# Transposed tail tiles of the attention weights: copied from PSUM by DVE in place of ACT

## The chip, the cores and the metric

The kernel runs on one core of one Trainium2 chip. The metric is the device time of one execution in microseconds. The engines are PE (matrix products), DVE (vector), ACT (scalar, activation functions), POOL (the general engine, here elementwise work) and SP (which issues DMAs).

## What is computed

One layer on x of shape (1, 512, 64, 64): a normalisation over the channels, attention with relative position bias over 4096 positions in 4 heads of 128, a residual, and then a layer in which each token is multiplied with one of eight 512x512 matrices, chosen by its first normalised feature. The attention, which the change is in:

```python
sim = jnp.einsum('bhid,bhjd->bhij', q, k)
sim = sim + rel_pos_bias(q, rel_height, rel_width)
attn = jax.nn.softmax(sim, axis=-1)
out = jnp.einsum('bhij,bhjd->bhid', attn, v)
```

## The kernel before

Three stages follow each other: `project` (q, k, v and the relative products, up to about 365 us), `attend` (to about 1858 us) and `bin_experts`. Products of fp32 quality are made of three fp16 or fp32r products of a high and a low half (`split_product`, lines 67 to 69). The change is in `attend`.

`attend` goes over 64 blocks: 4 heads times 16 blocks of 256 queries. A block has 8 steps; step s = (t, c) takes 128 queries (t of 0, 1) against 1024 keys (c of 0 to 3). Every engine runs its own list over the same steps, each with a lag, and semaphores tie the lists. In step s:

- PE makes the scores of step s into one of three PSUM pairs (`a_pair`, 128x1024 fp32), which it may do when DVE has finished the low half of step s - 7 there. In even steps it then turns the tails of steps s - 8 and s - 7 (`turn_tails`, L787), and then multiplies the weights of step s - 13 with V into `a_o` (`weigh`).
- POOL makes the position bias `a_pos` (L713).
- DVE makes the low half of step s - 6 (`low`, L900, out `a_r`), then the sum of scores and bias of step s with its running maximum (`bias`, L884, out `a_rows`, with an accumulator read `a_tops` behind it), and after steps 3 and 7 the maximum of the row (`maximum`, L892 and L894). Once in each block the addition of x (L922) comes after step 5, the denominators (L907, L909) after step 6, and the statistics (L931) after step 7.
- ACT makes the exponential of step s - 5 (`exponent`, L832), for which the sum of step s - 1 must be done, and the high fp16 half of the same step (`high`, L842).
- SP issues the DMA transposes of `a_r` into `a_p`, one per step, when both halves are there.

A step has 8 key tiles of 128. Seven are transposed by DMA, the eighth, the tail, by PE: `turn_tails` writes the high and low halves of the tails of two steps, four tiles of 128x128 fp16, into `a_turn` in PSUM, and a copy brings them to `a_p_tail` in SBUF (128x512 fp16). `weigh` reads them there. PE may turn the next tails when this copy is done, `TAIL_LAG` is 8 steps. Before the change the copy is ACT's (`copy_tails`, L852).

In odd blocks SP also stores the last result and loads the bias and q of a later group of two blocks; at the first block of a head the new keys and values come in.

Of the kernel before, what the change touches and what calls it, by code (L numbers as in the profile page):

```python
# [7 lines left out]
P = 128  # L8
# [20 lines left out]
CPT = T // CH  # L29
# [12 lines left out]
ACT = mybir.ActivationFunctionType  # L42
# [485 lines left out]
def attend(nc, sem, q_dram, k_dram, v_dram, rel_dram, x_t, h1_dram, stats, first, mv, ident, scales, k_sb, q_sb,  # L528
# [4 lines left out]
    STEPS = TPQ * CPT  # L533
# [8 lines left out]
    TAIL_LAG = 8  # L542
    PAIRS_PER_BLOCK = STEPS // 2
    FIRST_LAG, FIRST_STEP = 3, 3

    with ExitStack() as ctx:
        def sb(name, shape, dt=F32):
            return ctx.enter_context(nc.sbuf_tensor(name, shape, dt))
# [6 lines left out]
        p_tail = [sb(f"a_p_tail{i}", [P, CPT, 2, QB], F16) for i in range(2)]  # L555
# [14 lines left out]
        tail_ps = turn_ps[:, QB:].bitcast(F16)  # L570
# [14 lines left out]
        tail_turned = sem("a_tail_turned")  # L585
        tail_copied = sem("a_tail_copied")
        weighed = sem("a_weighed")
# [13 lines left out]
        def weights_of(like, s):  # L601

            return pair_ps[(like * STEPS + s + CPT) % PAIRS]
# [8 lines left out]
        def behind(n, like, s, lag):  # L612

            back, step = divmod(s - lag, STEPS)
            if not 0 <= like + back < NBLK:
                return None
            return n + back, like + back, step

        def all_blocks(eng, one):


            for n in range(NBLK + 2):
                one(n, n, n // LAP)

        with nc.Block() as block:
# [194 lines left out]
            @block.scalar  # L820
            def _(act):
                act.activation(ident_half[:, :], ident[:, :], ACT.Copy).then_inc(ident_ready, 1)

                def exponent(n, like, s):
                    t, c = divmod(s, CPT)
                    if c == 0:
                        act.wait_ge(neg_done, n * TPQ + t + 1)
                    if like * STEPS + s + CPT < NBLK * STEPS:
                        act.wait_ge(biased, n * STEPS + s + CPT + 1 + BEHIND)
                    else:  # L830
                        act.wait_ge(lo_done, n * STEPS + s + CPT - PAIRS - CPT + 1)
                    act.activation(weights_of(like, s)[:, :], rows[s][:, :], ACT.Exp, bias=neg_top[:, t:t + 1],  # L832
                                   scale=scales[:, TRUE_LOGITS:TRUE_LOGITS + 1],
                                   accum_out=sums[like % 2][:, t, c:c + 1]).then_inc(exp_done, 1)

                def high(n, like, s):
                    t, c = divmod(s, CPT)
                    act.wait_ge(exp_done, n * STEPS + s + 1)
                    if t or like:
                        act.wait_ge(turned[c], 16 * (n * TPQ + t))  # L840
                        act.wait_ge(tail_turned, n * PAIRS_PER_BLOCK + (s - CPT) // 2 + 1)
                    act.activation(r_both[c][:, :, 0, :], weights_of(like, s)[:, :].rearrange("p (j k) -> p j k", k=P),  # L842
                                   ACT.Copy, scale=2.0 ** P_UP).then_inc(hi_done, 1)

                def copy_tails(n, like, s):

                    t, c = divmod(s, CPT)
                    own = slice(t * P, (t + 1) * P)
                    act.wait_ge(tail_turned, n * PAIRS_PER_BLOCK + s // 2 + 1)
                    if t == 0 and like >= 2:  # L850
                        act.wait_ge(weighed, (n - 2) * STEPS + 2 * (c + 2))
                    act.activation(p_tail[like % 2][:, c:c + 2, :, own].rearrange("p c s q -> p (c s) q"),  # L852
                                   tail_ps[:, :].rearrange("p (x q) -> p x q", q=P), ACT.Copy).then_inc(tail_copied, 1)

                def copy_out(n, like):
                    act.wait_ge(weighed, (n + 1) * STEPS)
                    if like >= 1:
                        act.wait_ge(o_turned, n)
                    act.activation(o_t[:, :], o_ps[:, 0:QB], ACT.Copy,
                                   scale=scales[:, TRUE_VALUES:TRUE_VALUES + 1]).then_inc(o_copied, 1)  # L860

                def one(n, like, lap):
                    for s in range(STEPS):
                        if s == COPY_STEP and like >= 2:
                            copy_out(n - 2, like - 2)
                        late = behind(n, like, s, EXP_LAG)
                        if late:
                            exponent(*late)
                        tails = behind(n, like, s, TAIL_LAG)
                        if tails and s % 2 == 0:  # L870
                            copy_tails(*tails)
                        if late:
                            high(*late)

                all_blocks(act, one)

            @block.vector
            def _(dve):
                def bias(n, like, s):
                    t, c = divmod(s, CPT)  # L880
                    dve.wait_ge(pos_done, n * STEPS + s + 1)
                    dve.wait_ge(scored, n * STEPS + s + 1)
                    own_wait(dve, passed)
                    dve.tensor_tensor_reduce(  # L884
                        rows[s][:, :], score_of(like, s)[:, :], pos[c][:, :],
                        1.0, -3.0e38, ALU.add, ALU.max, tops[:, t, c:c + 1]) \
                       .then_inc(biased, 1)

                def maximum(n, t):
                    dve.wait_ge(biased, n * STEPS + (t + 1) * CPT + BEHIND)  # L890

                    dve.tensor_reduce(top[:, t:t + 1], tops[:, t, :], AX.X, ALU.max).then_inc(top_done, 1)  # L892
                    dve.wait_ge(top_done, n * TPQ + t + 1)
                    dve.tensor_scalar(neg_top[:, t:t + 1], top[:, t:t + 1], scales[:, TRUE_LOGITS:TRUE_LOGITS + 1], -1.0,  # L894
                                      ALU.mult, ALU.mult).then_inc(neg_done, 1)

                def low(n, like, s):
                    c = s % CPT
                    dve.wait_ge(hi_done, n * STEPS + s + 1)
                    dve.scalar_tensor_tensor(out=r_both[c][:, :, 1, :],  # L900
                                             in0=weights_of(like, s)[:, :].rearrange("p (j k) -> p j k", k=P),
                                             scalar=2.0 ** P_UP, in1=r_both[c][:, :, 0, :],
                                             op0=ALU.mult, op1=ALU.subtract).then_inc(lo_done, 1)

                def denominators(n, like):
                    dve.wait_ge(exp_done, (n + 1) * STEPS)
                    dve.tensor_reduce(total[:, :], sums[like % 2][:, :, :], AX.X, ALU.add).then_inc(total_done, 1)  # L907
                    dve.wait_ge(total_done, n + 1)
                    dve.reciprocal(inv[:, :], total[:, :]).then_inc(inv_done, 1)  # L909
# [17 lines left out]
                def statistics(n, like):  # L927
                    dve.wait_ge(o_done, n + 1)
                    own_wait(dve, passed)
                    for t in range(TPQ):  # L930
                        dve.bn_stats(stats[:, bass.ds(n * TPQ + t, 1), :].rearrange("p t s -> p (t s)"),  # L931
                                     o_out[:, tile_of(like, t), :]).then_inc(seen, 1)

                def one(n, like, lap):
                    for s in range(STEPS):
                        late = behind(n, like, s, LOW_LAG)
                        if late:
                            low(*late)
                        if like < NBLK:
                            bias(n, like, s)  # L940
                            if s % CPT == CPT - 1:
                                maximum(n, s // CPT)
                        if s == ADD_STEP and like >= 2:
                            add_input(n - 2, like - 2)
                        if s == SEE_STEP and like >= 2:
                            statistics(n - 2, like - 2)
                        if s == SUM_STEP and 1 <= like <= NBLK:
                            denominators(n - 1, like - 1)
                    if like == NBLK:
                        dve.wait_ge(seen, (NBLK - 1) * TPQ)  # L950
                        for t in range(JT - TPB):
                            merge_heads(dve, stats, mv, t, merged)
# [454 lines left out]
```

## Time and profile before

| | us |
|---|---|
| median of 3 runs | 2064.02 (2058.85 to 2070.46) |
| profiled execution | 2063.11 |
| its span, first to last instruction | 2061.3 |
| PE busy | 1903.4 |
| DVE busy | 1612.0 |
| ACT busy | 1483.7 |
| POOL busy | 1091.7 |

Busy times are sums over the whole span. In `project` and `bin_experts` DVE and ACT are idle for much of the time, so shares of the span say little about `attend`; windows that span whole blocks do.

### The profile page before, as it was taken

Reading aid. Unit: us, or ns where it says so; the run is one execution under the profiler, and the core shown is the slowest. Engines: PE = TensorE matmul, PEld = TensorE weight load, DVE = VectorE, ACT = ScalarE, POOL = GpSimd, SP = SyncE. Lnnn points to the kernel's source line nnn. Section 1 sums busy time; section 2 is a strip of 40 time slices with the busy share of each in tenths; the row PEclk is TensorE's granted clock in tenths of the full one; section 3 lists DMA queues with packets and bytes.
Section 4 is the critical chain, followed back from the end, with each engine's and each line's share of the span. In section 5 each row is a group of like instructions: output and inputs, shape, how many; then the busy total and the mean of one; then the engine's idle time right before and its main releaser. Section 6 shows DMA issues by size and latency. Waiting matters only on the chain. (4 is left out here: it accounts for less than half of the span.)

```text
span 2061.3 us, 37590 instructions
## 1 busy us (share of the span) xinstructions
PE 1903.4 (92%) x12708; PEld 1353.1 (66%) x12709; DVE 1612.0 (78%) x2737; ACT 1483.7 (72%) x2084; POOL 1091.7 (53%) x675
## 2 busy tenths in 40 slices
PE   4999999799999989999998999999899999981997
PEld 3777777366666655666665566666566666661776
DVE  5443442799999978999998899999889999977664
ACT  3333333698999978989998799999889999973111
POOL 1000000866666655766666566666566666624454
PEclk9999999899999999999999999999999999995999
DMA  4445545899999999999999999999999999996343
GB/s 154 151 137 160 166 148 164 177 181 192 188 187 188 192 213 187 191 182 194 187 187 218 200 184 185 189 189 191 211 211 187 186 187 190 188 169 189 112 144 97
DMA packets 1090341, 368.70 MB, mean 179 GB/s; under 512 B 979070, under 2 KB 1069694, under 8 KB 1090176
## 3 DMA queue, kind: packets, MB, share of 16 engines
q1 hardware_dynamic: 1083776, 347.65, 85.5%
q0 software_dynamic: 6400, 18.92, 2.9%
q8 instruction: 94, 1.54, 0.3%
q14 instruction: 71, 0.58, 0.1%
HBM read 72.84 MB, written 60.85 MB: 65 GB/s over the span
## 5 line engine op out<-in xcount | busy, mean ns | idle before, releaser
L713 POOL TENSOR_TENSOR a_pos<-bias_by_column,bias_by_row 128x1024 f32<-128x1024 f32 x512 | 973.0, 1901 | 812.0 <-DVE a_tops L884 453.0
L900 DVE SCALAR_TENSOR_TENSOR a_r<-a_pair,a_r 128x1024 f16<-128x1024 f32 x512 | 624.5, 1220 | 94.2 <-ACT a_r L842 86.6
L884 DVE CUSTOM_DVE_ANT_0 a_rows<-a_pair,a_pos 128x1024 f32<-128x1024 f32 x512 | 624.9, 1220 | 49.7 <-PE a_pair L69 32.9
L832 ACT ACTIVATE a_pair<-a_rows,a_neg_top,scales 128x1024 f32<-128x1024 f32 x512 | 619.4, 1210 | 46.0 <-DVE a_tops L884 45.6
L842 ACT ACTIVATE a_r<-a_pair 128x1024 f16<-128x1024 f32 x512 | 522.6, 1021 | 49.3 <-issue 23.1
L67 PE MATMUL a_o<-a_p,a_v 128*128 128x256 f16 x1792 | 489.1, 273 | 35.7 <-DMA a_p<-a_r 35.6
L69 PE MATMUL a_o<-a_p,a_v 128*128 128x256 f16 x1792 | 489.3, 273 | 0.0
L68 PE MATMUL a_o<-a_p,a_v 128*128 128x256 f16 x1792 | 489.3, 273 | 0.0
L67 PE MATMUL a_pair<-k,q 128*128 128x512 f16 x1024 | 391.3, 382 | 27.9 <-DVE a_r L900 11.2
L68 PE MATMUL a_pair<-k,q 128*128 128x512 f16 x1024 | 391.1, 382 | 0.0
L69 PE MATMUL a_pair<-k,q 128*128 128x512 f16 x1024 | 390.9, 382 | 0.0
L67 PEld LDWEIGHTS a_o<-a_p,a_v 128*128 128x128 f16 x1792 | 175.4, 98 | 79.6 <-issue 42.6
L436 DVE SCALAR_TENSOR_TENSOR p_out<-p_bank,scales,p_out 128x512 f16<-128x512 f32 x96 | 72.0, 750 | 193.8 <-ACT p_out L359 193.8
L359 ACT ACTIVATE p_out<-p_bank,scales 128x512 f16<-128x512 f32 x96 | 66.0, 688 | 186.9 <-PE p_bank L69 186.9
L68 PEld LDWEIGHTS a_o<-a_p,a_v 128*128 128x128 f16 x1792 | 175.4, 98 | 37.3
L852 ACT ACTIVATE a_p_tail<-a_turn 128x512 f16<-128x512 f16 x256 | 152.0, 594 | 63.5 <-PE a_turn L787 52.4
L69 PEld LDWEIGHTS a_o<-a_p,a_v 128*128 128x128 f16 x1792 | 175.6, 98 | 20.6
L69 PEld LDWEIGHTS a_pair<-k,q 128*128 128x128 f16 x1024 | 100.8, 98 | 122.8 <-issue 3.5
L67 PEld LDWEIGHTS a_pair<-k,q 128*128 128x128 f16 x1024 | 100.6, 98 | 106.1 <-issue 16.1
L68 PEld LDWEIGHTS a_pair<-k,q 128*128 128x128 f16 x1024 | 100.8, 98 | 67.8 <-issue 1.9
L787 PEld LDWEIGHTS a_turn<-a_ident_half,a_r 128*128 128x128 f16 x1024 | 79.1, 98 | 64.2 <-DVE a_r L900 3.8
L1173 ACT ACTIVATE f_xfhi<-f_turn 128x512 fp32r<-128x512 f32 x40 | 24.0, 599 | 124.1 <-PE f_turn L1131 124.1
(154 smaller groups left out, 2371.3 us busy)
## 6 DMA issues: line engine op xcount, KB each, us to landing
rel_products<-p_rel SPq DMA_DIRECT2D x32, 512.0 KB, 3.1
p_x<-x_t SPq DMA_DIRECT2D x8, 1024.0 KB, 5.8
q_halves<-p_out SPq DMA_DIRECT2D x32, 256.0 KB, 2.6
k_halves<-p_out SPq DMA_DIRECT2D x32, 256.0 KB, 2.6
v_halves<-p_out SPq DMA_DIRECT2D x32, 256.0 KB, 2.3
q<-q_halves SPq DMA_DIRECT2D x32, 256.0 KB, 3.9
k<-k_halves SPq DMA_DIRECT2D x16, 512.0 KB, 5.1
a_v<-v_halves SPq DMA_DIRECT2D x16, 512.0 KB, 5.0
```

The costliest lines, as they stand in the source:

```text
L67: pe.matmul(out, w_lo, m_hi, start=first, stop=False)
L68: pe.matmul(out, w_hi, m_lo, start=False, stop=False)
L69: return pe.matmul(out, w_hi, m_hi, start=False, stop=last)
L359: act.activation(half_of(idx, 0), whole_of(idx), ACT.Copy, scale=scale_of(idx)).then_inc(hi_done, 1)
L436: dve.scalar_tensor_tensor(out=half_of(idx, 1), in0=whole_of(idx), scalar=scale_of(idx), in1=half_of(idx, 0), op0=ALU.mult, op1=ALU.subtra ...
L713: pool.tensor_tensor(pos[c][:, :].rearrange("p (x y) -> p x y", y=SIDE), lw[own][:, k, :].unsqueeze(1).to_broadcast([P, CH // SIDE, SIDE]) ...
L787: mm = pe.transpose(tail_ps[:, k * P:(k + 1) * P], r_both[c + i][:, BY_DMA, half, :], ident_half[:, :])
L832: act.activation(weights_of(like, s)[:, :], rows[s][:, :], ACT.Exp, bias=neg_top[:, t:t + 1], scale=scales[:, TRUE_LOGITS:TRUE_LOGITS + 1] ...
L842: act.activation(r_both[c][:, :, 0, :], weights_of(like, s)[:, :].rearrange("p (j k) -> p j k", k=P), ACT.Copy, scale=2.0 ** P_UP).then_in ...
L852: act.activation(p_tail[like % 2][:, c:c + 2, :, own].rearrange("p c s q -> p (c s) q"), tail_ps[:, :].rearrange("p (x q) -> p x q", q=P), ...
L884: dve.tensor_tensor_reduce(rows[s][:, :], score_of(like, s)[:, :], pos[c][:, :], 1.0, -3.0e38, ALU.add, ALU.max, tops[:, t, c:c + 1]) \
L900: dve.scalar_tensor_tensor(out=r_both[c][:, :, 1, :], in0=weights_of(like, s)[:, :].rearrange("p (j k) -> p j k", k=P), scalar=2.0 ** P_UP ...
```

## The change

The copy of the turned tails is made by DVE, as a `tensor_copy`, between the low half of its step and the sum with the bias. ACT, which made it between the exponential and the high half, makes it no more. The waits of the copy (for the turning, and in the first steps of a block for the products of two blocks before), the semaphore that it raises, and its place in the step's count (even steps, lag 8) are the same.

```diff
@@ ACT @@
-                def copy_tails(n, like, s):
-                    t, c = divmod(s, CPT)
-                    own = slice(t * P, (t + 1) * P)
-                    act.wait_ge(tail_turned, n * PAIRS_PER_BLOCK + s // 2 + 1)
-                    if t == 0 and like >= 2:
-                        act.wait_ge(weighed, (n - 2) * STEPS + 2 * (c + 2))
-                    act.activation(p_tail[like % 2][:, c:c + 2, :, own].rearrange("p c s q -> p (c s) q"),
-                                   tail_ps[:, :].rearrange("p (x q) -> p x q", q=P), ACT.Copy).then_inc(tail_copied, 1)
...
                         late = behind(n, like, s, EXP_LAG)
                         if late:
                             exponent(*late)
-                        tails = behind(n, like, s, TAIL_LAG)
-                        if tails and s % 2 == 0:
-                            copy_tails(*tails)
-                        if late:
                             high(*late)
@@ DVE @@
+                def copy_tails(n, like, s):
+                    t, c = divmod(s, CPT)
+                    own = slice(t * P, (t + 1) * P)
+                    dve.wait_ge(tail_turned, n * PAIRS_PER_BLOCK + s // 2 + 1)
+                    if t == 0 and like >= 2:
+                        dve.wait_ge(weighed, (n - 2) * STEPS + 2 * (c + 2))
+                    dve.tensor_copy(p_tail[like % 2][:, c:c + 2, :, own].rearrange("p c s q -> p (c s) q"),
+                                     tail_ps[:, :].rearrange("p (x q) -> p x q", q=P)).then_inc(tail_copied, 1)
...
                         late = behind(n, like, s, LOW_LAG)
                         if late:
                             low(*late)
+                        tails = behind(n, like, s, TAIL_LAG)
+                        if tails and s % 2 == 0:
+                            copy_tails(*tails)
                         if like < NBLK:
                             bias(n, like, s)
```

The order of DVE before, steps 4 to 6 of a block in the middle of `attend` (L900 is the low half, L884 the sum and its accumulator read, L922 the addition of x):

```order
L900 SCALAR_TENSOR_TENSOR a_r2<-a_pair0,a_r2 128x8x128
L884 ISA a_rows4,a_tops<-a_pair2,a_pos0 128x1024
L884 ISA a_tops 128x1
L900 SCALAR_TENSOR_TENSOR a_r3<-a_pair1,a_r3 128x8x128
L884 ISA a_rows5,a_tops<-a_pair0,a_pos1 128x1024
L884 ISA a_tops 128x1
L922 SCALAR_TENSOR_TENSOR a_o_out<-a_turn,a_inv,a_x_own 128x128 x2
L900 SCALAR_TENSOR_TENSOR a_r0<-a_pair2,a_r0 128x8x128
L884 ISA a_rows6,a_tops<-a_pair1,a_pos2 128x1024
L884 ISA a_tops 128x1
```

The same steps of DVE after (L886 is the low half, L870 the sum, L918 the addition of x):

```order
L886 SCALAR_TENSOR_TENSOR a_r2<-a_pair0,a_r2 128x8x128
L898 COPY a_p_tail0<-a_turn 128x4x128
L870 ISA a_rows4,a_tops<-a_pair2,a_pos0 128x1024
L870 ISA a_tops 128x1
L886 SCALAR_TENSOR_TENSOR a_r3<-a_pair1,a_r3 128x8x128
L870 ISA a_rows5,a_tops<-a_pair0,a_pos1 128x1024
L870 ISA a_tops 128x1
L918 SCALAR_TENSOR_TENSOR a_o_out<-a_turn,a_inv,a_x_own 128x128 x2
L886 SCALAR_TENSOR_TENSOR a_r0<-a_pair2,a_r0 128x8x128
L898 COPY a_p_tail0<-a_turn 128x4x128
L870 ISA a_rows6,a_tops<-a_pair1,a_pos2 128x1024
L870 ISA a_tops 128x1
```

A COPY stands behind every second low half, ahead of the sum of that step. The order of ACT before, at the end of a block (L832 exponential, L842 high half, L852 the copy, L859 the copy of the result):

```order
L832 ACTIVATE a_pair1,a_sums0<-a_rows5,a_neg_top,scales 128x1024
L852 ACTIVATE a_p_tail0<-a_turn 128x4x128
L842 ACTIVATE a_r1<-a_pair1 128x8x128
L832 ACTIVATE a_pair2,a_sums0<-a_rows6,a_neg_top,scales 128x1024
L842 ACTIVATE a_r2<-a_pair2 128x8x128
L832 ACTIVATE a_pair0,a_sums0<-a_rows7,a_neg_top,scales 128x1024
L852 ACTIVATE a_p_tail0<-a_turn 128x4x128
L842 ACTIVATE a_r3<-a_pair0 128x8x128
L859 ACTIVATE a_o_t<-a_o,scales 128x256
```

The same place of ACT after:

```order
L842 ACTIVATE a_r1<-a_pair1 128x8x128
L832 ACTIVATE a_pair2,a_sums0<-a_rows6,a_neg_top,scales 128x1024
L842 ACTIVATE a_r2<-a_pair2 128x8x128
L832 ACTIVATE a_pair0,a_sums0<-a_rows7,a_neg_top,scales 128x1024
L842 ACTIVATE a_r3<-a_pair0 128x8x128
L849 ACTIVATE a_o_t<-a_o,scales 128x256
```

The high half now follows its exponential directly in every step.

## Rows read from the trace of the kernel before

**Rows 1.** The page: span, and busy time of each engine.

```profile
span 2061.3 us, 37590 instructions
PE 1903.4 (92%) x12708; PEld 1353.1 (66%) x12709; DVE 1612.0 (78%) x2737; ACT 1483.7 (72%) x2084; POOL 1091.7 (53%) x675
```

**Rows 2.** Windows, all engines: us, busy (count) by engine, clock, DMA share, GB/s.

```profile
428.58:699.09 270.51, 264.54 (x1946) 182.44 (x1945) 249.63 (x409) 246.35 (x349) 184.05 (x109) 1.00 1.05 187
699.09:801.66 102.57, 91.38 (x650) 60.59 (x649) 83.50 (x137) 81.37 (x117) 61.35 (x37) 0.98 1.10 210
801.66:1071.40 269.74, 264.55 (x1946) 182.51 (x1945) 249.51 (x409) 246.78 (x349) 184.08 (x109) 1.00 1.03 186
1071.40:1173.72 102.32, 91.44 (x650) 60.71 (x649) 83.36 (x138) 81.86 (x117) 61.34 (x37) 0.98 1.12 209
1173.72:1442.65 268.93, 264.58 (x1946) 182.34 (x1945) 249.32 (x409) 246.07 (x349) 184.07 (x109) 1.00 1.03 188
1442.65:1543.65 101.00, 90.80 (x650) 60.84 (x649) 83.35 (x137) 81.95 (x117) 61.35 (x37) 0.98 1.12 211
1543.65:1812.40 268.75, 264.91 (x1950) 182.77 (x1948) 249.69 (x409) 246.91 (x350) 184.08 (x109) 1.00 1.05 187
1026.63:1048.58 21.95, 21.95 (x164) 15.22 (x163) 20.79 (x35) 20.61 (x30) 15.34 (x10) 1.00 1.07 194
1003.03:1026.62 23.59, 22.10 (x164) 15.21 (x163) 20.94 (x35) 20.59 (x30) 15.33 (x10) 1.00 1.02 177
```

**Rows 3.** Timeline of DVE in an odd block: start, us, operation, [idle before].

```profile
1026.64 1.22 DVE L884 CUSTOM_DVE_ANT_0 a_rows<-a_pair,a_pos 128x1024 f32<-128x1024 f32 x1
1027.78 0.08 DVE L884 DVE_READ_ACCUMULATOR2_ANT a_tops<- 128x1 f32 x1
1027.78 1.22 DVE L900 SCALAR_TENSOR_TENSOR a_r<-a_pair,a_r 128x1024 f16<-128x1024 f32 x1
1028.97 1.23 DVE L884 CUSTOM_DVE_ANT_0 a_rows<-a_pair,a_pos 128x1024 f32<-128x1024 f32 x1
...
1030.38 1.23 DVE L900 SCALAR_TENSOR_TENSOR a_r<-a_pair,a_r 128x1024 f16<-128x1024 f32 x1 [0.18 <-ACT a_r L842]
...
1033.20 1.23 DVE L900 SCALAR_TENSOR_TENSOR a_r<-a_pair,a_r 128x1024 f16<-128x1024 f32 x1 [0.40 <-ACT a_r L842]
...
1038.64 1.23 DVE L900 SCALAR_TENSOR_TENSOR a_r<-a_pair,a_r 128x1024 f16<-128x1024 f32 x1 [0.29 <-ACT a_r L842]
```

**Rows 4.** Timeline of ACT in the same block, around one copy.

```profile
1031.66 0.60 ACT L852 ACTIVATE a_p_tail<-a_turn 128x512 f16<-128x512 f16 x1
1032.15 1.02 ACT L842 ACTIVATE a_r<-a_pair 128x1024 f16<-128x1024 f32 x1
```

**Rows 5.** Timeline of PE: a stall in an even block; the turning before that copy.

```profile
1017.77 0.27 PE L67 MATMUL a_o<-a_p,a_v 128*128 128x256 f16 x1 [1.49 <-DMA a_p<-a_r]
...
1031.23 0.39 PE L787 MATMUL a_turn<-a_ident_half,a_r 128*128 128x128 f16 x4
```

**Rows 6.** Groups by line and shape (count | busy us, mean ns | idle), and waits.

```profile
L852 ACT ACTIVATE a_p_tail<-a_turn 128x512 f16<-128x512 f16 x256 | 152.0, 594 | 63.5 <-PE a_turn L787 52.4
L922 DVE SCALAR_TENSOR_TENSOR a_o_out<-a_turn,a_inv,a_x_own 128x128 f32<-128x128 f32 x128 | 38.7, 344 | 6.8 <-PE a_turn L801 6.8
...
L894 DVE TENSOR_SCALAR a_neg_top<-a_top,scales 128x1 f32<-128x1 f32 x128 | 27.4, 214 | 4.6
L431 DVE TENSOR_TENSOR p_xlo<-p_turn,p_xhi 128x512 fp32r<-128x512 f32 x32 | 21.6, 681 | 0.0
L892 DVE TENSOR_REDUCE a_top<-a_tops 128x1 f32<-128x4 f32 x128 | 20.1, 157 | 4.4
L425 DVE TENSOR_SCALAR p_xn<-p_x,p_mv,p_rstd 128x512 f32<-128x512 f32 x32 | 15.3, 542 | 0.3
L1221 DVE COPY f_upto<-f_count 128x256 f32<-128x256 f32 x1 | 0.4, 425 | 1.0 <-PE f_count L1155 1.0
...
DVE a_r L900 <- ACT a_r L842: 86.6, 214, 2.1
```

## The prediction

> **What bounds the kernel now.** I read the busy shares first, then windows of whole blocks, then one undisturbed block instruction by instruction on DVE, ACT and PE, then the waits. The page names PE: busy 1903 of 2061 us [rows 1]. The windows say how it binds. Four stretches of 12 blocks (270.51, 269.74, 268.93 and 268.75 us, 1077.93 in all) give 22.46 us a block, at a granted clock of 1.00; three stretches of 4 blocks where the head changes (305.89 us in all) give 25.5 us a block [rows 2]. The quiet blocks come in pairs. An odd one, 1026.63 to 1048.58, has PE busy for 21.95 of 21.95 us: PE alone sets it. The even one before it took 23.59 us, PE busy 22.10 [rows 2]; in it PE waits 1.49 us for a DMA transpose before a product with V [rows 5]. Over the four stretches PE is busy 1058.58 of 1077.93 us, so 19.35 us idle, 0.81 a pair. Pair: 2 x 22.46 = 44.92 us.
>
> What matters is how close the next engine stands. DVE is busy 20.79 of the 21.95 us, ACT 20.61 [rows 2]. So the copy moves from one nearly full engine to another nearly full one, and PE, the present bound, loses nothing: it turns the same tails as before.
>
> **DVE's own time in a block.** In the odd block three subtractions of the low halves wait for ACT: 0.18, 0.40 and 0.29 us [rows 3]. Where nothing waits, the accumulator read of 0.08 us runs under the next instruction (both begin at 1027.78); with a wait it lies open, three times. Own time: 21.95 - 0.87 - 0.25 = 20.83 us.
>
> **What the change adds: four copies on DVE in each block.** The trace has no DVE instruction that reads 16-bit data from PSUM, so the price is bounded. Below: the only COPY of DVE out of PSUM, 128x256 in 4-byte words, took 425 ns [rows 6]; it moves as many bytes per partition as the new one (512 elements of 2 bytes). Above: a subtraction of 128x512 elements out of PSUM took 681 ns [rows 6]: the same count of elements. I take the lower row, since it is the same operation with the same source memory and the same bytes, and since a one-source operation on 512 elements (542 ns [rows 6]) is already under the two-source one; both ends stay in the range. It could be below 425 only if an instruction's fixed part were smaller than there. Back to back, an instruction on DVE costs about 0.03 us less than its duration (1.22 us long, the next begins 1.19 us after it [rows 3]): 0.39 us a copy, or 0.65 at the upper end.
>
> The Trainium skill speaks to this choice (VectorE: DVE Perf Modes, Why PSUM operands drop a tier): a PSUM operand allows at most the mode that packs two 16-bit elements per cycle, never the double-port ones. The lower row agrees with that mode; no row here shows it. By the cycle table of the same page (120 cycles plus the elements over the mode's factor, at 0.96 GHz) the copy would be an estimated 0.39 us packed and 0.66 unpacked, so the sum would come out about the same by the page as by my rows.
>
> Four copies: 4 x 0.39 = 1.56. DVE's own time becomes 20.83 + 1.56 = 22.39 us, above PE's 21.95. **DVE becomes the bound.**
>
> **What the change takes away.** ACT loses four copies of 594 ns [rows 6]. In the order of ACT each stood between an exponential and the high half of the same step, so it lay on the way from DVE's sum with the bias through ACT back to DVE's low half: 3.74 us from the start of the sum to the start of the low half two steps on without a copy (1026.64 to 1030.38), 4.23 with one (1028.97 to 1033.20) [rows 3]; the copy itself began at 1031.66, right behind the end of PE's turning (1031.23 + 0.39) [rows 4, 5]. With the copy gone all these ways are 3.74 us. DVE's own work over the same distance is sum 1.14, low half 1.19, sum 1.14 = 3.47 us. From the sum of an odd step it has a new copy in between (3.86); from that of step 2 or 6 a maximum (0.16 + 0.21), from that of step 4 the addition of x (2 x 0.34) [rows 6]. All of these are over 3.74, so DVE still waits at one place, 0.27 us, after the sum of step 0. Of the 0.87 + 0.25 = 1.12 us of waiting 0.27 stays, and the copies put 1.56 where 1.12 was: block = 22.39 + 0.27 = 22.66 us, against 21.95.
>
> **The new wait.** The copy waits on DVE for PE's turning, which comes after the scores of the same step. Behind it in DVE's queue stand the sum with the bias, then the low half, whose end frees the PSUM pair for PE's next scores and starts SP's transposes. Before, the sum needed the scores alone. In the block at 1028.97 to 1033, low half from 1030.38 to 1031.61, turning over at 1031.62 [rows 3, 5]: the copy would have waited for 0.01 us. Once DVE is the slower of the two, PE comes earlier and this costs nothing. It costs something in the even block: behind PE's stall on the DMA, turning (0.39, in part under the end of the scores [rows 5]) and copy (0.39) lie between PE's scores and DVE's sum, and DVE's own way to that place is longer by a copy too, so at most 0.39 is left; I take 0.2. No DMA is moved, and SP and POOL keep their order; POOL was busy 15.34 of the 21.95 us [rows 2].
>
> **The sum.** The DMA stall (0.81 a pair) delays transposes that DVE's low halves start, so I carry it whole, with the 0.2 above: pair = 2 x 22.66 + 1.0 = 46.3 us, 1.4 more than 44.92. Twenty-four pairs: +34 us. The 12 blocks at the head changes wait for keys and have DVE idle for 55.7 of 305.9 us (busy 83.50, 83.36 and 83.35 [rows 2]); four copies each are 19 us of work, mostly in those holes: +4. The four blocks at the beginning and end: +2. The other stages don't change. Against the profiled execution (2063.1 us, its span 2061.3 [rows 1]), which lies 0.9 us under the median of the runs, 2063 + 40 = 2103; in terms of the median, 2104 us.
>
> **Rivals.**
> 1. The stalls absorb part of it: what DVE runs late, the DMAs run ahead, and the 1.0 us vanishes. Pair = 45.3, +0.4 x 24 = 10, with the rest +3: 2076 us. For it: the wait is 1.49 us in one even block [rows 5] and 0.81 on average, so small shifts move it. Against it: the transposes start from DVE's own low halves and so move with them.
> 2. The copy goes by elements: 0.65 us. Own time 20.83 + 2.60 + 0.27 = 23.70; pair 48.4, +3.5 x 24 = 84, head changes and ends +15: 2162 us.
> 3. Not slower: the copy is cheap enough for DVE to stay under the old pair. That asks 2 x (20.83 + 0.27) + 8c of at most 44.92, so c of at most 0.34 us, and the stall absorbed too; the deciding place is DVE between low half and sum. It gives 2063; at c = 0.28 the pair is 44.4, which is -12 us, and with 6 fewer at the head changes 2045. Against it: half as many elements took 425 ns.
> 4. The change doesn't do what it says: excluded by the order, where every second low half is followed by the COPY and ACT has none.
>
> **How the numbers follow.** Forecast (2088 to 2120) 0.60; rival 1 (2070 to 2088) 0.17; rival 2 0.12; rival 3 0.11, of which 0.04 under 2054. The likeliest gives 2104. Leaving out rival 3 alone keeps 0.88; the range 2073 to 2166 takes in both ends of the copy's price and a good part of rival 1, some 0.85. A measurement of this kernel can tell about 0.5%, 10 us, from no change. Faster by more: 0.04. Within: 0.07 of rival 3 and 0.03 of rival 1 = 0.10. Slower: 0.86.
>
> **What would show it.** In the changed profile: DVE's copy at 0.42 us (0.68: rival 2); no copy on ACT and ACT's busy time 152 us lower; DVE busy about 99% of an odd block and that block near 22.7 us, with PE busy for 21.95 of it; PE waiting for DVE's low halves before its scores, which it hardly does now; DVE's waits for ACT's high halves (86.6 us now [rows 6]) down to about 20; the pairs near 46.3 us. The prediction is wrong if odd blocks stay at 21.95 (DVE's own time overestimated), if DVE waits long for the turning (then the new wait, not the added work, is the cost), or if PE's granted clock falls in its new gaps.

## The result and the profile after

The changed kernel takes 2070.76 us (median of 17 runs), the kernel before beside it 2064.02: ratio 1.003, interval 1.002 to 1.004. That is slower by 6.7 us. The forecast was 2104 us, slower by 40, with a range from 2073: the sign was right, the size was wrong by a factor of six, and the time lies below the range. The profiled execution took 2071.67 us, its span 2069.9.

The page of the changed kernel, the lines that answer to [rows 1] and the new copy's group (count | busy us, mean ns | idle, its releaser):

```profile
span 2069.9 us, 37590 instructions
PE 1904.8 (92%) x12708; PEld 1353.2 (65%) x12709; DVE 1664.4 (80%) x2993; ACT 1382.4 (67%) x1828; POOL 1092.1 (53%) x675
...
L898 DVE COPY a_p_tail<-a_turn 128x512 f16<-128x512 f16 x256 | 106.8, 417 | 43.4 <-PE a_turn L787 43.3
```

The copy is 417 ns long, the lower bound of the prediction. But DVE's busy time grew by 52 us, not by 107. A copy adds only 0.33 us to DVE's queue, as shown below, so some 84 us in all. The rest went because fewer accumulator reads lie open and because short waits that had read as busy time closed (both under "DVE's own time" further down). The windows of the same blocks as in [rows 2] (engines in the same order), last an odd and an even block:

```profile
429.97:700.36 270.39, 264.39 (x1946) 182.39 (x1945) 259.09 (x457) 227.68 (x301) 184.12 (x108) 1.00 1.04 187
700.36:803.21 102.85, 92.30 (x650) 61.54 (x649) 87.09 (x153) 75.64 (x101) 61.36 (x36) 0.97 1.12 209
803.21:1073.67 270.46, 264.90 (x1946) 182.18 (x1945) 259.00 (x457) 227.31 (x301) 184.13 (x108) 1.00 1.05 186
1073.67:1176.23 102.56, 90.98 (x650) 60.85 (x649) 86.99 (x153) 75.64 (x101) 61.36 (x36) 0.98 1.11 207
1176.23:1448.62 272.39, 265.15 (x1946) 181.96 (x1945) 258.93 (x458) 226.84 (x301) 184.10 (x108) 1.00 1.03 186
1448.62:1551.50 102.88, 91.15 (x650) 60.85 (x649) 87.11 (x153) 75.65 (x101) 61.36 (x36) 0.98 1.09 209
1551.50:1820.52 269.02, 264.76 (x1948) 182.57 (x1947) 258.87 (x458) 227.51 (x301) 184.09 (x108) 1.00 1.03 187
938.90:960.86 21.96, 21.96 (x164) 15.25 (x163) 21.54 (x40) 19.00 (x26) 15.35 (x9) 1.00 1.12 173
915.81:938.90 23.09, 22.11 (x164) 15.17 (x163) 21.66 (x39) 18.99 (x26) 15.51 (x10) 1.00 0.95 190
```

The odd block still takes PE's 21.96 us, at full granted clock, with DVE busy 21.54 of them. PE is still the bound. DVE shows 0.4 us idle, but 0.32 of that is a wait for ACT, so its real room is smaller. The four quiet stretches make 1082.26 us, 4.3 more than before; the head changes 308.29, 2.4 more. So a pair of blocks is 45.09 us where the forecast had 46.3. The growth is uneven: the third stretch is 3.5 us longer (272.39 for 268.93 us), the other three together 0.9 us. These are single executions, and those of one kernel differ by more than that (2065.23 to 2074.34 us), so they don't say where the 6.7 us arise.

Why DVE fits is seen on its timeline in that odd block:

```profile
938.90 1.21 DVE L870 CUSTOM_DVE_ANT_0 a_rows<-a_pair,a_pos 128x1024 f32<-128x1024 f32 x1
940.04 0.08 DVE L870 DVE_READ_ACCUMULATOR2_ANT a_tops<- 128x1 f32 x1
940.04 1.22 DVE L886 SCALAR_TENSOR_TENSOR a_r<-a_pair,a_r 128x1024 f16<-128x1024 f32 x1
941.18 1.21 DVE L870 CUSTOM_DVE_ANT_0 a_rows<-a_pair,a_pos 128x1024 f32<-128x1024 f32 x1
942.32 0.08 DVE L870 DVE_READ_ACCUMULATOR2_ANT a_tops<- 128x1 f32 x1
942.64 1.23 DVE L886 SCALAR_TENSOR_TENSOR a_r<-a_pair,a_r 128x1024 f16<-128x1024 f32 x1 [0.24 <-ACT a_r L842]
943.78 0.42 DVE L898 COPY a_p_tail<-a_turn 128x512 f16<-128x512 f16 x1
944.11 1.22 DVE L870 CUSTOM_DVE_ANT_0 a_rows<-a_pair,a_pos 128x1024 f32<-128x1024 f32 x1
```

From a low half to the next instruction it is 1.14 us (940.04 to 941.18), not the 1.19 that I read in [rows 3]. From the copy to the sum it is 0.33 us (943.78 to 944.11), not 0.39. An instruction here holds DVE's queue for 0.08 us less than its duration when the next one has nothing to wait for. The one listed wait in the block is where the forecast put it, after the sum of step 0; the low half starts 0.32 us after the accumulator read.

Counted start to start, with the smallest distance of each kind, the block's queue holds 8 sums of 1.14, 8 low halves of 1.13, 4 copies of 0.33, and 2.06 us of small groups (two maxima 0.88, addition of x 0.52, denominators 0.27, statistics 0.39): 21.56 us before the parts are rounded. With the wait, 21.88. PE needs 21.95. (In the block shown the distances add up to 21.64: some are up to 0.05 us longer than the smallest of their kind. With the wait that is the block's 21.96, so the block follows PE and DVE is 0.08 us ahead of it.)

### The profile page after: what moved, and what is told of

It is laid out like the page before. It is cut to its first block and busy times, and to the rows that moved or that the text cites. A ratio compares the mean times of both kernels' runs of the same rounds, so it can differ in the third digit from the quotient of the medians.

```text
span 2069.9 us, 37590 instructions
## 1 busy us (share of the span) xinstructions
PE 1904.8 (92%) x12708; PEld 1353.2 (65%) x12709; DVE 1664.4 (80%) x2993; ACT 1382.4 (67%) x1828; POOL 1092.1 (53%) x675
## 5 line engine op out<-in xcount | busy, mean ns | idle before, releaser
L832 ACT ACTIVATE a_pair<-a_rows,a_neg_top,scales 128x1024 f32<-128x1024 f32 x512 | 617.8, 1207 | 173.3 <-DVE a_tops L870 163.1
L886 DVE SCALAR_TENSOR_TENSOR a_r<-a_pair,a_r 128x1024 f16<-128x1024 f32 x512 | 622.8, 1216 | 41.9 <-ACT a_r L842 41.4
L870 DVE CUSTOM_DVE_ANT_0 a_rows<-a_pair,a_pos 128x1024 f32<-128x1024 f32 x512 | 622.2, 1215 | 14.3 <-PE a_pair L69 7.0
L842 ACT ACTIVATE a_r<-a_pair 128x1024 f16<-128x1024 f32 x512 | 524.4, 1024 | 83.0 <-issue 46.5
L67 PE MATMUL a_o<-a_p,a_v 128*128 128x256 f16 x1792 | 490.0, 273 | 41.3 <-DMA a_p<-a_r 40.8
L898 DVE COPY a_p_tail<-a_turn 128x512 f16<-128x512 f16 x256 | 106.8, 417 | 43.4 <-PE a_turn L787 43.3
```

Source lines behind the costliest of these rows:

```text
L67: pe.matmul(out, w_lo, m_hi, start=first, stop=False)
L870: dve.tensor_tensor_reduce(rows[s][:, :], score_of(like, s)[:, :], pos[c][:, :], 1.0, -3.0e38, ALU.add, ALU.max, tops[:, t, c:c + 1]) \
L886: dve.scalar_tensor_tensor(out=r_both[c][:, :, 1, :], in0=weights_of(like, s)[:, :].rearrange("p (j k) -> p j k", k=P), scalar=2.0 ** P_UP ...
L898: dve.tensor_copy(p_tail[like % 2][:, c:c + 2, :, own].rearrange("p c s q -> p (c s) q"), tail_ps[:, :].rearrange("p (x q) -> p x q", q=P) ...
```

## The experiments

**1. The copy made twice.** Does DVE really stand 0.07 us below PE, or has it more room?

```diff
+        spare = [sb(f"a_spare{i}", [P, 4 * P], F16) for i in range(4)]
...
                     if t == 0 and like >= 2:
                         dve.wait_ge(weighed, (n - 2) * STEPS + 2 * (c + 2))
+                    if True:
+                        dve.tensor_copy(spare[s // 2][:, :], tail_ps[:, :])
                     dve.tensor_copy(p_tail[like % 2][:, c:c + 2, :, own].rearrange("p c s q -> p (c s) q"),
```

> The changed kernel with every copy on DVE made twice (the second into a spare tile), so with four more copies in a block. Theory now: a copy takes 0.33 us of DVE's queue (start to start), DVE's own time in a block of the changed kernel is about 21.6 us, just under PE's 21.95, so that the change was hidden. Four more give 22.9 us, and DVE becomes the bound: odd blocks near 22.95 us, 2110 to 2120 us in all. Rival (DVE has more room than that, or the copies ride in holes that PE leaves): the odd blocks stay at 21.95 us and the time under 2080 us. The recorded step (0.39 us a copy, own time 22.39 us before the doubling): odd blocks near 24.2 us, about 2170 us.

Measured: 2115.41 us, ratio 1.0268 (1.0247 to 1.0288). The window of an odd block of this kernel:

```profile
1051.66:1074.87 23.21, 22.64 (x164) 14.79 (x163) 22.79 (x44) 18.88 (x25) 15.34 (x9) 1.00 1.01 182
```

Now DVE is the bound: busy 22.79 of 23.21 us, and its one listed wait is again the 0.32 us for ACT. The expectation had 22.95, without that wait. In this block DVE never waits for PE, so its distances are the smallest there are. They add up to 22.89 us, and less four copies that is the 21.56 above. So 21.56 + 4 x 0.33 + 0.32 = 23.21 isn't a test of the count, it is where the count comes from. The tests are the two kernels of experiment 2.

**2. The copy as a two-source operation, and one copy more.** Two other sizes of the same term.

```diff
-                    dve.tensor_copy(p_tail[like % 2][:, c:c + 2, :, own].rearrange("p c s q -> p (c s) q"),
-                                     tail_ps[:, :].rearrange("p (x q) -> p x q", q=P)).then_inc(tail_copied, 1)
+                    dve.scalar_tensor_tensor(out=p_tail[like % 2][:, c:c + 2, :, own].rearrange("p c s q -> p (c s) q"),
+                                             in0=tail_ps[:, :].rearrange("p (x q) -> p x q", q=P), scalar=1.0,
+                                             in1=ident_half[:, :].unsqueeze(1).to_broadcast([P, 4, P]),
+                                             op0=ALU.mult, op1=ALU.add).then_inc(tail_copied, 1)
```

> The changed kernel with DVE's copy written as a two-source operation (times 1, plus a constant fp16 tile of identities, so the tails come out larger by 1 in 2^15 on a diagonal): the same elements, at one element per cycle. Theory now, with slots from the traces of the changed kernel and of the doubled copy: DVE's queue holds 21.56 us in a block with four copies of 0.33 us, plus 0.32 us of waiting for ACT after the sum of step 0, so 21.88 us, just under PE's 21.95. At about 0.60 us a copy (690 ns long) it is 21.56 + 4 x 0.27 + 0.32 = 22.96 us: odd blocks near 22.95 us and 2104 to 2110 us in all (the doubled copy gave 23.21 and 2115). Rival 2 of the prediction had 23.70 and 2162 us. A copy that had already gone by single elements would leave the time at about 2070.

```diff
+        spare = [sb(f"a_spare{i}", [P, 4 * P], F16) for i in range(4)]
...
+                    if s == 0:
+                        dve.tensor_copy(spare[s // 2][:, :], tail_ps[:, :])
                     dve.tensor_copy(p_tail[like % 2][:, c:c + 2, :, own].rearrange("p c s q -> p (c s) q"),
```

> The changed kernel with one further copy on DVE in each block (into a spare tile, with the copy of step 0). Theory now: 21.88 + 0.33 = 22.21 us a block on DVE, over PE's 21.95, so the knee lies inside this step: odd blocks near 22.2 us, 2076 to 2082 us. If DVE has more room than that (0.4 us or more), odd blocks stay at 21.95 and the time within 2 us of the changed kernel.

Measured: by element 2102.38 us, ratio 1.0199 (1.018 to 1.0219); one more 2075.50, ratio 1.0066 (1.0046 to 1.0085). The group of the copy by element, then an odd block of that kernel:

```profile
L898 DVE SCALAR_TENSOR_TENSOR a_p_tail<-a_turn,a_ident_half 128x512 f16<-128x512 f16 x256 | 174.5, 682 | 30.8 <-PE a_turn L787 30.6
```

```profile
1047.01:1069.96 22.95, 22.64 (x164) 14.93 (x163) 22.53 (x39) 18.88 (x25) 15.34 (x9) 1.00 1.03 186
```

And an odd block of the kernel with one copy more:

```profile
1032.11:1054.33 22.22, 22.22 (x165) 15.28 (x164) 21.80 (x40) 18.89 (x25) 15.35 (x9) 1.00 1.10 187
```

Counted, before the runs: 22.96 and 22.21 us; measured: 22.95 and 22.22. The times are 1.6 and 0.5 us under the expected ranges; the kernel before was at 2062.31 beside them, for 2064.02. Two further sizes of added work fall on the sum to 0.01 us, so the knee lies where it says, within 0.33 us above the changed kernel. In the last row PE looks busy for all 22.22 us although its work is 21.95: the ends of matmuls are modelled and spread over short waits. A PE busy to 100% is no proof that PE is the bound; the period is.

The copy of 512 fp16 elements out of PSUM took 417 ns, as long as one of 256 fp32 words there (0.42 us in experiment 3); the same 512 elements by the two-source operation took 682. The Trainium skill says that an operand in PSUM allows at most the mode that packs two 16-bit elements (VectorE: DVE Perf Modes, Why PSUM operands drop a tier). The copy's row agrees with that mode.

**3. DVE's added work without ACT's relief.** The kernel before, ACT's copy in place, with a DVE copy of as many bytes ahead of every second low half.

```diff
+        spare = [sb(f"a_spare{i}", [P, 4 * P], F16) for i in range(4)]
...
                     dve.wait_ge(hi_done, n * STEPS + s + 1)
+                    if s % 2 == 0:
+                        dve.tensor_copy(f32(spare[s // 2][:, :]), weights_of(like, s)[:, 0:2 * P])
                     dve.scalar_tensor_tensor(out=r_both[c][:, :, 1, :],
```

> The kernel before, ACT's copy in place, with a DVE copy of as many bytes (128x256 fp32 from PSUM, the weights) in front of every second low half: DVE's added work without ACT's relief. Theory (the relief of ACT is what makes room): from the sum of an odd step to the low half two steps on 4.24 us through ACT, or DVE's own work where that is more (4.53 and 4.57 us at two places), with a low half of 1.13 behind each: 22.10 us a block against 21.95, odd blocks near 22.1, time 2073 to 2077 us. Rival (ACT's relief is worth nothing, only DVE's work counts): odd blocks at 21.95, the time of the changed kernel, 2069 to 2071 us.

Measured: 2077.14 us, ratio 1.007 (1.0055 to 1.0085). Windows of an odd block and of the even one before it:

```profile
1033.53:1055.43 21.90, 21.90 (x164) 15.14 (x163) 21.48 (x39) 20.57 (x30) 15.35 (x9) 1.00 1.14 192
1011.00:1033.53 22.53, 21.27 (x159) 14.68 (x157) 20.91 (x38) 19.95 (x29) 15.34 (x9) 1.00 0.98 187
```

The time is the theory's, the odd block is the rival's: 21.90, not 22.10. So my account of the way through ACT with the copy in it (4.24 us) was wrong for this kernel; its timeline has ACT's copy begin right behind the exponential, and the low halves of odd steps don't wait. DVE's one listed wait is the same 0.32 us, and the count is the same 21.88. So the relief of ACT didn't make the room in the quiet block. The kernel is still some 8 us slower than the changed one (ratio 1.007 against 1.003). In the profiles PE's wait for transposes is 44.2 us here, against 40.8, and its wait for DVE's low halves before its scores 15.7 against 11.0. How much of the 8 us is ACT's relief isn't shown, since DVE's copy stands ahead of the low half here and behind it in the changed kernel.

**4. What the 6.7 us are.** Two theories: the copies' work delays DVE's low halves and with them the DMA transposes (A), or the sum standing behind PE's turning and the copy does it (B). First the copy cut to 4 columns:

```diff
-                    dve.tensor_copy(p_tail[like % 2][:, c:c + 2, :, own].rearrange("p c s q -> p (c s) q"),
-                                     tail_ps[:, :].rearrange("p (x q) -> p x q", q=P)).then_inc(tail_copied, 1)
+                    dve.tensor_copy(p_tail[like % 2][:, c, 0, own][:, 0:4], tail_ps[:, 0:4]).then_inc(tail_copied, 1)
...
+                pe.wait_ge(cleared, 2)
...
+                for i in range(2):
+                    dve.memset(p_tail[i][:, :, :, :], 0.0).then_inc(cleared, 1)
                 all_blocks(dve, one)
```

> The changed kernel with a DVE copy of 4 columns in place of 512: same place, same waits, same semaphore, most of the work gone (most of the tail tiles stay zero, so the products with V leave out the tails). Theory A (the remaining cost of the change is work: the copies make DVE's low halves later against PE, so the DMA transposes start later and PE waits longer for them): at or under the kernel before, 2060 to 2064 us. Theory B (the cost is the wait for PE's turning, put in front of the sum): as slow as the changed kernel, 2069 to 2072 us.

Then the copy behind the sum:

```diff
-                        tails = behind(n, like, s, TAIL_LAG)
-                        if tails and s % 2 == 0:
-                            copy_tails(*tails)
                         if like < NBLK:
                             bias(n, like, s)
+                        tails = behind(n, like, s, TAIL_LAG)
+                        if tails and s % 2 == 0:
+                            copy_tails(*tails)
+                        if like < NBLK:
                             if s % CPT == CPT - 1:
```

> The changed kernel with DVE's copy behind the sum with the bias in place of ahead of it. The work on DVE is the same, but the sum no longer stands behind PE's turning. Theory A (work delays the low halves, and so the transposes): about the changed kernel, 2068 to 2071 us. Theory B (the wait for the turning ahead of the sum): back to the kernel before, 2062 to 2065 us.

And in the kernel before, ACT's copy behind the high half:

```diff
                         if late:
                             exponent(*late)
+                        if late:
+                            high(*late)
                         tails = behind(n, like, s, TAIL_LAG)
                         if tails and s % 2 == 0:
                             copy_tails(*tails)
-                        if late:
-                            high(*late)
```

> The kernel before with ACT's copy behind the high half in place of ahead of it: no work is moved, but the way from DVE's sum through ACT to the low half is 3.74 us everywhere. Theory A: low halves and transposes come up to 0.4 us earlier against PE, PE waits less for the transposes, 2058 to 2062 us. Rival (the way through ACT has no hold on PE's waits): 2063 to 2065 us, within 2 us of the kernel before.

Measured: 4 columns 2063.66 us, ratio 1.0015 (1.0003 to 1.0026); behind the sum 2062.82, ratio 1.0011 (0.9999 to 1.0024); ACT's copy behind 2060.83, ratio 1.0004 (0.999 to 1.0018). (The kernel before was at 2059.72 on this chip, so the absolute figures of the expectations are read as ratios.) PE's waits for transposes (us in total, times, longest), first of the changed kernel, then with 4 columns, behind the sum, and ACT's copy behind its high half:

```profile
PE a_o L67 <- DMA a_p<-a_r: 40.8, 33, 3.0
```

```profile
PE a_o L67 <- DMA a_p<-a_r: 33.9, 31, 2.7
PE a_pair L67 <- DVE a_p_tail L955: 6.9, 1, 6.9
```

```profile
PE a_o L67 <- DMA a_p<-a_r: 36.7, 32, 2.7
```

```profile
PE a_o L67 <- DMA a_p<-a_r: 31.7, 30, 2.4
```

The kernel before has 35.6 us of it in 32 waits. The changed kernel is the highest of the five, in time too. That order isn't firm. Each is one profile, and the kernels of experiments 1 and 2, with more work ahead of the sum than the changed kernel, have 37.3 to 38.6 us of this wait. ACT's copy behind its high half took 3.9 us off the wait of the kernel before and nothing measurable off its time, so there the rival of the expectation came out.

The 4-column kernel lost time at the very start, where PE waited 6.9 us for the clearing of the tiles. In the kernel before it waits 4.9 us at that place for something else, and its first product of scores comes 2.8 us earlier (364.21 for 366.98). Without these 2.8 us (0.0013 of the time) the ratio would be 1.0002. So with the work cut and the wait kept the cost is gone, against B alone. With the work kept and moved behind the sum some two thirds of it are gone by the ratios, against A alone, but here the two intervals touch (0.9999 to 1.0024 and 1.002 to 1.004). The reading that fits both is that the copy's length at that place costs. The trace shows it at PE's stall in the even block. The changed kernel, PE resuming after its wait and DVE's next sum:

```profile
1019.25 0.27 PE L67 MATMUL a_o<-a_p,a_v 128*128 128x256 f16 x1 [1.12 <-DMA a_p<-a_r]
```

```profile
1022.28 0.42 DVE L898 COPY a_p_tail<-a_turn 128x512 f16<-128x512 f16 x1 [0.92 <-PE a_turn L787]
1022.62 1.21 DVE L870 CUSTOM_DVE_ANT_0 a_rows<-a_pair,a_pos 128x1024 f32<-128x1024 f32 x1
```

The kernel before, the sum behind the stall that ended at 1017.77 [rows 5]:

```profile
1020.71 1.23 DVE L884 CUSTOM_DVE_ANT_0 a_rows<-a_pair,a_pos 128x1024 f32<-128x1024 f32 x1 [0.83 <-PE a_pair L69]
```

From PE's resuming to DVE's sum it was 2.94 us and is 3.37: 0.43 us, the end of the turning and the copy. How much of this a pair pays isn't shown. The mean pair grew by 0.18 us (45.09 against 44.91), but 3.5 of those 4.3 us lie in one stretch. With differences of 0.1 to 0.3% between these kernels the split is a reading, not a proof.

**5. Without the stalls.** What makes PE wait in the even blocks, and does the change still cost anything when it is gone? First the bias loads left out beyond the first three groups, in both kernels (the attention is then computed with the wrong bias); then only spread, one per step (`load_bias_part` issues one of the four DMAs of `load_bias`), with q's load last, in both kernels.

```diff
-                        if s == 3 and last and group + 2 < GROUPS:
+                        if s == 3 and last and group == 0:
...
-                            pool.wait_ge(bias_loaded[like // PER_GROUP % RINGS], 64 * (lap + 1))
+                            pool.wait_ge(bias_loaded[like // PER_GROUP % RINGS], 64)
```

> The kernel before without the later loads of the position bias (only the first three groups are loaded, all others reuse them, so the attention is computed with the wrong bias): 116 of the 128 small-packet loads are gone. Theory: PE's wait for transposes in every even block, 0.8 us on average in the quiet stretches, is the queueing of transposes behind these loads; without them 24 x 0.8 us and some more at the head changes go, 2036 to 2046 us. Rival (the store and the other loads of the group cause it): over 2055 us.

> The changed kernel with the same loads left out (the attention is computed with the wrong bias). Theory (the 6.7 us that the change costs arise where PE waits for transposes, because DVE's low halves come later against PE): without these waits the two kernels are within 2 us of each other. Rival (the cost is DVE's tight queue anywhere, or the head changes): 5 us or more over the same kernel without the change.

```diff
                         if s == 3 and last and group + 2 < GROUPS:
                             sp.wait_ge(biased, group * PER_GROUP * STEPS + BEHIND)
-                            load_bias(group + 2)
-                        if s == 4 and last and group + 2 < GROUPS:
+                        if 3 <= s < 7 and last and group + 2 < GROUPS:
+                            load_bias_part(group + 2, s - 3)
+                        if s == 7 and last and group + 2 < GROUPS:
```

> The kernel before with the four bias loads of a group issued one per step (steps 3 to 6 of the odd block) and q's load in step 7, in place of all four in step 3 and q in step 4. Theory (transposes queue behind a burst of small packets): the wait in the even block shrinks by half or more, 2050 to 2056 us. Rival (the DMA engines are busy anyway and the lost time only moves to another step): within 3 us of the kernel before.

> The changed kernel with the same spread loads. Theory: the gap between the changed kernel and the kernel before shrinks with PE's waits for transposes: 1 to 4 us over the same kernel without the change. Rival: still 6 to 7 us over it.

| | us | ratio to the kernel before |
|---|---|---|
| loads left out, without the change | 2016.80 | 0.9783 (0.9766 to 0.9799) |
| loads left out, with the change | 2020.71 | 0.9806 (0.9789 to 0.9822) |
| loads spread, without the change | 2031.08 | 0.9852 (0.9833 to 0.987) |
| loads spread, with the change | 2034.27 | 0.9868 (0.9848 to 0.9888) |

The loads were the cause, and worth more than expected. Leaving out the bias loads shows it for them alone; spreading them moved q's load as well, and that part isn't separated. The group of PE's products behind the transposes in the kernel with spread loads (35.6 us of waiting in the kernel before), and a quiet stretch of 12 blocks of it:

```profile
L67 PE MATMUL a_o<-a_p,a_v 128*128 128x256 f16 x1792 | 489.4, 273 | 7.5 <-DMA a_p<-a_r 7.5
```

```profile
1152.84:1416.63 263.79, 263.79 (x1946) 182.65 (x1945) 248.29 (x410) 246.65 (x349) 184.07 (x109) 1.00 1.09 193
```

263.79 / 12 = 21.98 us a block, PE's own time, where it was 22.46. The kernel before with spread loads is 1.5% faster than it was, and so faster than both kernels of this case.

The change's own cost shrank from 6.7 us to 3.9 and 3.2 between the medians. Each pair of intervals overlaps, so whether those last 3 us are real isn't settled. The expectation of at most 2 us was not shown. The quiet blocks themselves cost the same with and without the change once nothing stalls. The four quiet stretches of 12 blocks with the loads left out, in sum, without the change and with it:

```profile
sum 1054.05, PE 1054.05 PEld 731.57 DVE 997.00 ACT 988.73 POOL 736.78; mean PE 263.51 PEld 182.89 DVE 249.25 ACT 247.18 POOL 184.20
```

```profile
sum 1053.66, PE 1053.66 PEld 731.05 DVE 1033.14 ACT 911.42 POOL 736.86; mean PE 263.42 PEld 182.76 DVE 258.29 ACT 227.85 POOL 184.21
```

That is 21.96 and 21.95 us a block, with DVE's added work fully hidden. If the last 3 us are real, they lie outside these stretches. The profiled spans can't tell: here the kernel with the change has the shorter one (2016.5 against 2022.0 us), against the medians.

## Why the prediction was wrong

- **PE binds, in pairs of blocks.** Right, and it still does. The forecast that DVE takes over was wrong: its count of DVE's block, 22.66 us, was 0.78 too high (21.88). The prediction named this sign itself: odd blocks that stay at 21.95, DVE's own time overestimated.
- **DVE's own time, 20.83 us.** This step failed most. Start to start it is 21.56 - 1.33 = 20.23. I had taken the block less the waits that the timeline lists. But two kinds of waits aren't listed. Where the sum's scores had only just come, it starts 0.02 to 0.08 us late, while the low half before it still shows as busy: 0.33 us in the block. The sum at 1031.58, for one, starts 0.18 us after PE's last product of scores ends (1031.40), just as the sum behind the stall of experiment 4 does (1020.71 after 1020.53), where the wait is listed. And an idle time of 0.12 us ahead of the low half behind the reciprocal (at 1044.29) is too short for the list; that low half starts 0.20 us later than it does behind the same instruction where nothing waits. With some hundredths more this is the 0.60 us. The rows that could have told were in the same block of the kernel before:

```profile
1035.99 1.22 DVE L900 SCALAR_TENSOR_TENSOR a_r<-a_pair,a_r 128x1024 f16<-128x1024 f32 x1
1037.12 1.22 DVE L884 CUSTOM_DVE_ANT_0 a_rows<-a_pair,a_pos 128x1024 f32<-128x1024 f32 x1
...
1044.00 0.17 DVE L909 RECIPROCAL a_inv<-a_total 128x2 f32<-128x2 f32 x1
1044.29 1.22 DVE L900 SCALAR_TENSOR_TENSOR a_r<-a_pair,a_r 128x1024 f16<-128x1024 f32 x1
```

  1.13 us from start to start in the first two rows, 1.19 in [rows 3]: the shorter one is the instruction's price, the longer one has a wait in it. From the reciprocal to the low half it is 0.29 us here and 0.09 in the changed kernel (956.22 to 956.31).
- **The copy, 0.39 us in the queue.** Its duration was right (417 ns for 425), its place in the queue was 0.33. Same error: duration less 0.03, from the 1.19. (The 542 ns row that the prediction also leans on reads `p_x`, which a DMA brings into SBUF, so it says nothing of copies out of PSUM.)
- **The remaining wait for ACT.** Right in place and nearly in size (0.32 for 0.27): the way through ACT is 3.74 us as forecast (938.90 to 942.64), and DVE's own work over it 3.42, not 3.47. Corrected sum: 20.23 + 1.33 + 0.32 = 21.88, just hidden under 21.95. Both errors had one sign, and the whole forecast hung on 22.66 being over 21.95, a margin of 3%.
- **The new wait.** Right in place: at one stall the sum comes 0.43 us later. It was carried as 0.2 us a pair of at most 0.39. The mean pair grew by 0.18, but that is the sum of everything that changed, and 3.5 of its 4.3 us lie in one stretch, so the closeness may be luck. Experiments 4 and 5 bear this term out as the main part of what the change costs; they don't prove it. It was a side term in the forecast.
- **ACT's relief.** Seen as what makes room in every block. Experiment 3 shows no such thing in the odd block. Elsewhere it may be worth a part of 8 us.
- **The rivals.** Rival 1 had the stalls vanish; they stayed (40.8 us). That its range of 2070 to 2088 us holds the measured 2070.76 is luck. Rival 2's mechanism came out when forced (2102 us, not 2162: the same mis-sized own time). Rival 3 named the right place, DVE between low half and sum, and asked for a copy of at most 0.34 us. It measured 0.33. But that limit was worked out with the own time of 20.83 and with the stall absorbed, and neither came true, so the match is luck too. (Leaving out rival 3 alone would have kept a chance of 0.89, by the chances given; the 0.88 is a slip that changes nothing.)

## What to carry to other kernels

When work moves onto an engine that is nearly full, count that engine's queue from start to start of instructions that had nothing to wait for, taking the smallest distance of each kind; durations and listed idle times overstate it. If the count comes within a few per cent of the bound, say that both outcomes are open. And before moving work between engines, look at the stall that repeats at a fixed place: here the order of some DMA issues was worth 31 us, more than four times what the copy's move cost.

## What the hardware showed that I had not expected

- Two DVE instructions, the second with nothing to wait for, start 0.08 us closer than the first one's duration: 1.14 for 1.22 us, 0.33 for 0.41.
- Four bias loads of 64 KB, issued in a row among the DMA transposes, held PE up by 0.8 us in a quiet pair of blocks: spreading them over four steps, with q's load behind them, took 31 us from the kernel, leaving them out 45 us. In the profiles the spreading takes 20.8 us off the four quiet stretches (1057.09 for 1077.93 us) and 11.8 off the three head changes (294.11 for 305.89). The 116 loads left out are 31553 packets, some 240 bytes each; whether it is the packets' size or the number of loads that delays the transposes isn't separated.
